# Attention over sixteen sequences on one core: projections three pairs ahead, denominators spread by DMA and normalised by GpSimd, values projected ahead of the last output product

## The chip, the cores and the metric

The kernel runs on one core of a Trainium2 chip. The metric is the time of one execution on the device in microseconds (us). Engines are named as the profile names them: PE is TensorE (PEld its weight loads), DVE is VectorE, ACT is ScalarE, POOL is GpSimd, and SP is the engine that issues nearly all DMAs here, in the order in which they are written.

## What is computed

The input x is 16 sequences of 512 tokens of 256 numbers, all fp32. The reference, cut down:

```python
x  = x_in
xn = layernorm(x)
# attention: 16 heads of 64, queries and keys through latents of 128
h   = layernorm(xn) * ln_scale + ln_bias
q, k, v = heads(h @ w_down_q.T @ w_up_q.T), heads(h @ w_down_kv.T @ w_up_k.T), heads(h @ w_down_kv.T @ w_up_v.T)
q, k = rope(q), rope(k)                     # pairs of neighbours turned by cos and sin
attn = softmax(q @ k.T / 8)                 # 512 x 512 for each head
a = (attn @ v) @ w_out.T + xn
# feed-forward: 8 experts, each takes the 1024 tokens with its best scores still free
f = xn + gelu(layernorm(xn) @ w1[e] + b1[e]) @ w2[e] + b2[e]
return x + a + f
```

## The kernel before

Three stages follow one another. The **layer-norm stage** takes four sequences at a time: DVE normalises into `zb[..., 0:D]`, ACT writes the part that is later added to the output (`2 * xn + x`) into `zb[..., D:2D]`, PE transposes and makes the experts' scores, and SP stores `zb`. The loads of the next four sequences (L90) wait for both halves (L96, L98). The **feed-forward stage** comes last and is not touched.

The **attention stage** is the long one. Its work runs over 16 sequences, and in each over 8 pairs of heads; the loop of each engine holds two sequences. The order on each engine is written out by hand and held together by counting semaphores. In pair p of a sequence, where g numbers the pairs through all sequences:

- **Projection and rotation of keys and queries, two pairs ahead.** PE projects k and q of pair p+2 into the PSUM bank `xb` (at_mixed). DVE multiplies by cos and sin (`rotate`, L940). SP swaps neighbouring partitions with two DMAs each (`cross`, L417 and L418; at_crossed). POOL adds (`sum_k` L1056, `sum_q` L1050). ACT rounds the sums to fp32r (`rounded`), DVE and POOL subtract for the low part (`k_rest` L924, `q_rest` L929 and, on POOL, L1043), and SP copies one half of the partitions to the other (`stack`, L431 and L432).
- **Row maxima, one pair ahead.** PE multiplies queries by keys of pair p+1 in four pieces (`mxs(0)` to `mxs(3)`, L546) into one bank pair, `mb`; DVE reduces each piece (`red(0)` to `red(3)`, L933) before PE may write the next.
- **Scores, exponentials, values, of pair p.** PE makes scores (L564, L565) into two ring buffers, ACT takes the exponential (L737), PE multiplies by the values (L575) into `po` and sums the exponentials with a matrix of ones (L587, `denominators`) into `xb`.
- **Normalising, of pair p-1.** DVE transposes the sums (L948), PE adds them (L594), DVE takes reciprocals (L952), transposes them back (L954) and multiplies `po` (`normalise`, L961) into `oT`, from which PE makes the output product after the eighth pair (`out_pair`, L615), again into `mb`. DVE adds that to `zr` (L1006), which signals `out_done`; SP then stores `zr` (L465).

The first thing of a sequence on PE is `values` (24 matrix products into the ring). `transpose_z` and `latents` of the next sequence stand in pairs 4 and 5. The expert routing is small DVE work between the pairs; in the last two sequences POOL also issues 64 indirect DMAs for it (L1063).

Waits that the steps below use, on PE and on DVE:

```python
                if j == 0 and p == 1:
                    pe.wait_ge(out_done, b + OUT0)          # mxs(0) in pair 0 of a sequence
...
                if not (isinstance(g, int) and g == 0):
                    dve.wait_ge(qr_ready if what == "q" else kr_ready, g)   # rotate of pair g: POOL's sum of pair g - 1
```

## Time and profile before

| | before |
|---|---|
| median of 3 runs | 3257.17 us (3253.25 to 3263.53) |
| the profiled execution | 3254.68 us, of which 3252.8 us is its span |
| PE busy | 2807.8 us, 86% of the span |
| DVE, ACT, POOL busy | 2105.6, 1174.9, 871.4 us |
| mean granted TensorE clock | 0.914 of full speed |
| layer-norm stage | from the start to 140 us |
| attention stage | from 140 us to about 2827 us |

A row of the timeline reads: start in us, duration in us, engine, line, operation, output and inputs, count, and in brackets the idle time of that engine just before it and what ended it. PE products overlap in their pipeline, so a row of several lasts a little less than the sum of single ones.

### The profile page before, as it was taken

The page shows a single profiled execution, that of the slowest core. Times are in us where ns is not written, and L with a number is a line of the kernel's source. Part 1 is how long each engine was busy: PE and PEld are TensorE (multiplying, and loading weights), DVE is VectorE, ACT ScalarE, POOL GpSimd, SP SyncE. Part 2 cuts the span into 40 slices and gives each one's busy share as a digit, 9 for nine tenths or more (in the row PEclk, how much of TensorE's full clock was granted, in tenths as well). Part 3 has the DMA queues.
Part 4 walks back from the last instruction along what each step waited for, and adds up shares of the span by engine and source line. Part 5 has one row for each costly group of instructions (what it writes and reads, how often), then busy time and mean ns, then how long its engine had stood idle before and what let it go on. Part 6 is the DMA issues. An engine that isn't in the chain of part 4 may idle for free. (4 is left out here: it accounts for less than half of the span.)

```text
span 3252.8 us, 43436 instructions
## 1 busy us (share of the span) xinstructions
PE 2807.8 (86%) x12978; PEld 1713.7 (53%) x12978; DVE 2105.6 (65%) x3174; ACT 1174.9 (36%) x1575; POOL 871.4 (27%) x657
## 2 busy tenths in 40 slices
PE   3579988998889888988898889888988887599998
PEld 1244545554545455545454545454545453388887
DVE  4468675867586758675867586758675545256665
ACT  3434343434343434343434343434343322133332
POOL 2122221212121212121213121312132433234433
PEclk8779999999999999999999999999999888799999
DMA  6322221222122212222222222222223322232431
GB/s 221 141 65 69 59 69 56 68 59 67 57 69 59 66 57 69 59 66 58 68 59 66 60 66 60 65 60 66 62 62 59 55 50 49 60 117 92 126 114 39
DMA packets 161957, 234.92 MB, mean 72 GB/s; under 512 B 34096, under 2 KB 79152, under 8 KB 161712
## 3 DMA queue, kind: packets, MB, share of 16 engines
q1 hardware_dynamic: 151344, 206.80, 22.2%
q0 software_dynamic: 10368, 25.21, 2.4%
q8 instruction: 110, 1.80, 0.2%
q14 instruction: 135, 1.11, 0.1%
HBM read 63.59 MB, written 33.59 MB: 30 GB/s over the span
## 5 line engine op out<-in xcount | busy, mean ns | idle before, releaser
L737 ACT ACTIVATE at_probs<-at_ring 128x1024 f32<-128x1024 f32 x512 | 525.4, 1026 | 777.9 <-PE at_ring L565 777.8
L933 DVE TENSOR_REDUCE at_mx<-at_maxima 128x2 f32<-128x1024 f32 x512 | 624.0, 1219 | 166.0 <-PE at_maxima L546 161.7
L575 PE MATMUL at_out<-at_probs,at_V 128*64 128x512 f32 x2048 | 624.9, 742 | 0.8 <-DVE at_oT L961 0.8
L546 PE MATMUL at_maxima<-at_kA,at_qC 128*128 128x512 f32 x1024 | 374.5, 449 | 210.7 <-DVE at_mx L933 171.7
L1056 POOL TENSOR_TENSOR at_kr<-at_rot,at_crossed 128x512 f32<-128x512 f32 x128 | 164.2, 1283 | 1308.1 <-DMA at_crossed<-at_rot 1308.1
L564 PE MATMUL at_ring<-at_qC,at_kA 128*128 128x512 f32 x1024 | 437.6, 427 | 27.1 <-issue 27.1
L565 PE MATMUL at_ring<-at_qD,at_kB 65*128 65x512 f32 x1024 | 423.6, 414 | 0.0
L546 PEld LDWEIGHTS at_maxima<-at_kA,at_qC 128*128 128x128 f32 x1024 | 181.0, 200 | 365.9 <-DVE at_mx L933 204.2
L575 PEld LDWEIGHTS at_out<-at_probs,at_V 128*64 128x64 f32 x2048 | 153.3, 166 | 396.4 <-issue 388.2
L940 DVE TENSOR_TENSOR at_rot<-at_mixed,at_turns 128x1024 f32<-128x1024 f32 x256 | 313.5, 1225 | 56.8 <-PE at_mixed L487 42.7
L924 DVE TENSOR_TENSOR at_kA<-at_kr,at_kA 64x512 fp32r<-64x512 f32 x256 | 204.8, 800 | 195.3 <-ACT at_kA L730 187.8
L727 ACT CAST at_qC<-at_qr 64x512 fp32r<-64x512 f32 x256 | 157.7, 616 | 417.3 <-POOL at_qr L1050 414.2
L1050 POOL TENSOR_TENSOR at_qr<-at_rot,at_crossed 128x512 f32<-128x512 f32 x128 | 162.0, 1266 | 346.2 <-DVE at_qD L929 295.3
L587 PE MATMUL at_mixed<-at_probs,ones 128*32 128x512 f32 x2048 | 246.2, 598 | 9.2 <-DVE at_rt_work L857 9.2
L564 PEld LDWEIGHTS at_ring<-at_qC,at_kA 128*128 128x128 f32 x1024 | 207.7, 203 | 77.3 <-issue 32.2
L1043 POOL TENSOR_TENSOR at_qD<-at_qr,at_qC 64x512 fp32r<-64x512 f32 x128 | 212.1, 1657 | 107.7 <-ACT at_kA L730 107.5
L565 PEld LDWEIGHTS at_ring<-at_qD,at_kB 65*128 65x128 f32 x1024 | 207.7, 203 | 43.4
L615 PE MATMUL at_maxima<-at_wo,at_oT 128*128 128x256 f32 x1024 | 228.9, 382 | 0.0
L615 PEld LDWEIGHTS at_maxima<-at_wo,at_oT 128*128 128x128 f32 x1024 | 192.0, 190 | 37.8 <-issue 13.0
L1274 PE MATMUL ff_ps_o<-ff_w,ff_hh 128*128 128x256 f32 x1536 | 201.8, 283 | 9.3 <-DVE ff_hh L1365 9.3
L1274 PEld LDWEIGHTS ff_ps_o<-ff_w,ff_hh 128*128 128x128 f32 x1536 | 197.5, 188 | 20.5 <-DVE ff_hh L1365 12.0
L948 DVE STREAM_TRANSPOSE at_rec<-at_mixed 128x512 f32<-128x512 f32 x128 | 91.8, 717 | 136.9 <-PE at_mixed L587 124.7
(163 smaller groups left out, 3479.4 us busy)
## 6 DMA issues: line engine op xcount, KB each, us to landing
at_crossed<-at_rot SPq DMA_DIRECT2D x512, 128.0 KB, 2.0
at_qC<-at_qC SPq DMA_DIRECT2D x256, 128.0 KB, 2.2
at_kB<-at_kA SPq DMA_DIRECT2D x256, 128.0 KB, 2.4
rows_scratch<-ln_zb SPq DMA_DIRECT2D x16, 1024.0 KB, 8.5
at_zr<-rows_scratch SPq DMA_DIRECT2D x32, 512.0 KB, 3.5
ff_raw<-in_w SPq DMA_DIRECT2D x16, 1024.0 KB, 8.0
ln_x<-in_x SPq DMA_DIRECT2D x16, 512.0 KB, 3.8
rows_scratch<-at_zr SPq DMA_DIRECT2D x16, 512.0 KB, 3.3
```

The lines of the kernel that those rows point to most:

```text
L546: last = T.matmul(mb[:, i], qC[:, par, head, q * P:(q + 1) * P], kA[:, par, head], start=True, stop=True)
L564: T.matmul(slot[:, head], kA[:, par, head, keys], qC[:, par, head], start=True, stop=False)
L565: last = T.matmul(slot[:, head], kB[0:DH + 1, par, head, keys], qD[0:DH + 1, par, head], start=False, stop=True)
L575: last = T.matmul(po[head * DH:(head + 1) * DH], V[:, kt, h * DH:(h + 1) * DH], probs[:, p % 2, kt, head], start=(kt == 0), stop=(kt == TQ ...
L587: last = T.matmul(xb[r:r + 32], t["ones"][:, 0:32], probs[:, p % 2, 2 * half + j, head], start=(half == 0), stop=(half == TQ // 2 - 1))
L615: last = T.matmul(mb[:, q // 2, (q % 2) * D:(q % 2 + 1) * D], oT[:, p, q * P:(q + 1) * P], wo[:, p], start=(p == 0 and q % 2 == 0), stop=( ...
L737: A.activation(probs[:, p % 2, kt], ring[ring_local(b, "S", p, kt) % 2][:], ACT.Exp, scale=SCALE).then_inc(ring_read, 1)
L924: V_.tensor_tensor(kA[o, par, head], kr[s], kA[s, par, head].bitcast(F32), ALU.subtract).then_inc(alo_ready, 1)
L933: V_.tensor_reduce(mx[:, 2 * j:2 * j + 2], mb[:], AX.X, ALU.max, negate=True).then_inc(m_read, 1)
L940: V_.tensor_tensor(rot[:, 0 if what == "q" else 1], xb[:].unsqueeze(1).broadcast_to([P, 2, S]), turns[:], ALU.mult).then_inc(x_read, 1)
L1043: G.tensor_tensor(qD[0:DH, p % 2, 0], qr[0:DH], qC[0:DH, p % 2, 0].bitcast(F32), ALU.subtract).then_inc(qlo_ready, 1)
L1274: last = T.matmul(acc(q), xx, ww, start=(f == 0 and m == 0 and q % 2 == 0), stop=(f == NF - 1 and m == 2), skip_group_check=True)
```

## The change

What it does, part by part:

1. `AHEAD = 3`: projections, rotations and crossings run three pairs ahead and not two. POOL's sums, ACT's rounding and the stacking stay where they were, two pairs ahead and one. `transpose_z` and `latents` move from pairs 4 and 5 to 3 and 4. `q_rest` on DVE moves from behind `red(2)` to behind `red(0)`.
2. The denominators no longer pass through DVE transposes and PE. ACT copies the sums out of `xb` (`sums_copied`). SP gathers four of their rows with four DMAs into 128 partitions of 4 numbers (`gather_sums`). DVE adds and takes reciprocals of 128x8 (`reciprocals`). SP writes them to DRAM (`rows_of_reciprocals`) and reads them back over all 128 partitions (`spread_reciprocals`).
3. ACT copies `po` to `oT` (`out_copied`), and POOL multiplies by `rec` there (`normalise`). PE's product with the values now waits for ACT's copy.
4. `values(b+1)` moves from the start of a sequence to the place ahead of the last `out_pair` of the one before.
5. ACT no longer writes the second half of `zb`. SP stores one half, the loads wait for DVE alone, and ACT makes the added part in pair 6 (`residual`: four activations) from x, which SP loads in place of that half.

```diff
-                    sp.wait_ge(sem["base_ready"], GB * i + k + 1)
-                    sp.sem_inc(sem["passed"], 1)
...
-                    sp.dma_start(t["rows_by_seq"][GB * i + k], zb[:, k]).then_inc(sem[f"stored{k}"], 16)
+                    sp.dma_start(t["rows_by_seq"][GB * i + k][:, :, 0:D], zb[:, k]).then_inc(sem[f"stored{k}"], 16)
...
+            def gather_sums(xs, g, p):
+                sp.wait_ge(rec_ready, g + REC0)
+                sp.wait_ge(x_read, x_at(xs, ("den", p)) + 1)
+                for r in range(4):
+                    sp.dma_start(den_col[:, r], den[32 * r:32 * r + 1].rearrange("o (p c) -> o p c", c=QC)).then_inc(den_gathered, 16)
+            def rows_of_reciprocals(g):
+                sp.wait_ge(rec_loaded, 16 * g + 16 * REC0)
+                sp.wait_ge(rec_ready, g + 1 + REC0)
+                sp.dma_start(t["rec_rows"].rearrange("h (p c) -> p h c", c=QC), rec_col[:]).then_inc(rec_row, 16)
+            def spread_reciprocals(g):
+                sp.wait_ge(o_done, g + O0)
+                sp.wait_ge(rec_row, 16 * (g + 1) + 16 * REC0)
+                sp.dma_start(rec[:], t["rec_rows"].unsqueeze(1).broadcast_to([2, DH, S])).then_inc(rec_loaded, 16)
...
                     if not last or p + 1 < PAIRS:
                         stack(g + 1, p + 1, 1)
-                    if not last or p + 2 < PAIRS:
-                        for what in ("k", "q"):
-                            cross(x_at(xs, (what, p + 2)), what, g + 2)
+                    if p:
+                        gather_sums(xs, g - 1, p - 1)
+                    if not last or p + AHEAD < PAIRS:
+                        cross(x_at(xs, ("k", p + AHEAD)), "k", g + AHEAD)
+                        cross(x_at(xs, ("q", p + AHEAD)), "q", g + AHEAD)
+                    if p:
+                        rows_of_reciprocals(g - 1)
+                        spread_reciprocals(g - 1)
...
-                values(b)
...
-                    if p == 3:
-                        den_merged(xs, PAIRS - 1)
+                    if p == PAIRS - 1 and not last:
+                        values(b + 1)
                     out_pair(b, p)
...
+            def sums_copied(xs, g, p):
+                act.wait_ge(x_full, x_at(xs, ("den", p)) + 1)
+                A.copy(den[:], xb[:]).then_inc(x_read, 1)
+            def out_copied(b, g, p):
+                act.wait_ge(pv_full, g + 1 + PV0)
+                A.copy(oT[:, p], po[:]).then_inc(o_copied, 1)
...
-                V_.transpose(rec[:], xb[:]).then_inc(x_read, 1)
...
-                V_.tensor_tensor(oT[:, p], po[:], rec[:], ALU.mult).then_inc(o_done, 1)
+            def reciprocals(g):
+                dve.wait_ge(den_gathered, 64 * (g + 1) + 64 * REC0)
+                V_.tensor_tensor(den_sum[:], den_col[:, 0::2], den_col[:, 1::2], ALU.add).then_inc(den_summed, 1)
+                V_.reciprocal(rec_col[:], den_sum[:]).then_inc(rec_ready, 1)
...
+            def normalise(g, p):
+                pool.wait_ge(rec_loaded, 16 * (g + 1) + 16 * REC0)
+                pool.wait_ge(o_copied, g + 1 + O0)
+                G.tensor_tensor(oT[:, p], oT[:, p], rec[:], ALU.mult).then_inc(o_done, 1)
```

On PE, at the end of a sequence, the output product (at_maxima from at_wo and at_oT; four rows are one pair of heads) is followed before the change by the values (at_ring from at_wv and at_cl):

```order
L615 MATMUL at_maxima<-at_wo,at_oT 128x256 x12
L593 REGISTER_ALU
L594 MATMUL at_mixed<-at_rec,merge 128x16
L615 MATMUL at_maxima<-at_wo,at_oT 128x256 x20
L491 ISA
L485 MATMUL at_ring<-at_wv,at_cl 128x512
L486 MATMUL at_ring<-at_wv,at_cl 128x512
...
L546 MATMUL at_maxima<-at_kA,at_qC 128x512 x2
```

and with the change the last four products stand behind the values, directly ahead of mxs(0) of the next sequence:

```order
L647 MATMUL at_maxima<-at_wo,at_oT 128x256 x28
L528 ISA
L522 MATMUL at_ring<-at_wv,at_cl 128x512
L523 MATMUL at_ring<-at_wv,at_cl 128x512
...
L524 MATMUL at_ring<-at_wv,at_cl 128x512
L647 MATMUL at_maxima<-at_wo,at_oT 128x256 x4
L573 ISA
L579 ISA
L580 ISA
L583 MATMUL at_maxima<-at_kA,at_qC 128x512 x2
```

The 24 products of the values thus move from between the last output product and mxs(0) to ahead of that product.

On POOL, one pair before the change is these rows (q_rest, sum_k, sum_q):

```order
L1043 TENSOR_TENSOR at_qD<-at_qr,at_qC 64x512
L1053 ISA
L1055 REGISTER_ALU
L1056 TENSOR_TENSOR at_kr<-at_rot,at_crossed 128x512
L1050 TENSOR_TENSOR at_qr<-at_rot,at_crossed 128x512
```

and with the change the product with the reciprocals stands behind the sums, ahead of the next pair's q_rest:

```order
L1085 TENSOR_TENSOR at_qD<-at_qr,at_qC 64x512
L1095 ISA
L1097 REGISTER_ALU
L1098 TENSOR_TENSOR at_kr<-at_rot,at_crossed 128x512
L1092 TENSOR_TENSOR at_qr<-at_rot,at_crossed 128x512
L1101 ISA
L1103 TENSOR_TENSOR at_oT<-at_oT,at_rec 128x512
```

On SP, one pair with the change ends with the two crossings, the reciprocals' way to DRAM and back, and then comes the stacking for the next pair:

```order
L418 DMA at_crossed<-at_rot 64x512
L419 DMA at_crossed<-at_rot 64x512
L457 DMA rec_scratch<-at_rec_col 128x2x4
L463 REGISTER_ALU
L465 DMA at_rec<-rec_scratch 128x1x512
L426 REGISTER_ALU
L430 ISA
L432 DMA at_qC<-at_qC 64x512
L433 DMA at_kB<-at_kA 64x512
```

Before it, the stacking followed the crossings directly; the wait at L463 is for the write to DRAM to have landed.

## Rows read from the trace of the kernel before

**Rows 1.** The page: busy time, share of the span and instructions of each engine

```profile
PE 2807.8 (86%) x12978; PEld 1713.7 (53%) x12978; DVE 2105.6 (65%) x3174; ACT 1174.9 (36%) x1575; POOL 871.4 (27%) x657
```

**Rows 2.** Timeline of PE, pair 7 of a sequence, then the output product

```profile
1452.09 0.73 PE L546 MATMUL at_maxima<-at_kA,at_qC 128*128 128x512 f32 x2
...
1461.21 0.85 PE L546 MATMUL at_maxima<-at_kA,at_qC 128*128 128x512 f32 x2 [1.92 <-DVE at_mx L933]
1461.99 4.31 PE L575 MATMUL at_out<-at_probs,at_V 128*64 128x512 f32 x12
...
1469.29 5.45 PE L615 MATMUL at_maxima<-at_wo,at_oT 128*128 128x256 f32 x24
...
1474.72 8.88 PE L615 MATMUL at_maxima<-at_wo,at_oT 128*128 128x256 f32 x40
```

**Rows 3.** Timeline of PE in pair 4 of the same sequence

```profile
1406.48 0.73 PE L546 MATMUL at_maxima<-at_kA,at_qC 128*128 128x512 f32 x2 [0.92 <-DVE at_mx L933]
1407.14 2.79 PE L575 MATMUL at_out<-at_probs,at_V 128*64 128x512 f32 x12
```

**Rows 4.** Timeline of DVE, the pair of rows 2

```profile
1452.85 1.23 DVE L933 TENSOR_REDUCE at_mx<-at_maxima 128x2 f32<-128x1024 f32 x1 [0.20 <-PE at_maxima L546]
...
1456.58 1.23 DVE L940 TENSOR_TENSOR at_rot<-at_mixed,at_turns 128x1024 f32<-128x1024 f32 x1
...
1459.94 1.22 DVE L933 TENSOR_REDUCE at_mx<-at_maxima 128x2 f32<-128x1024 f32 x1
1461.18 0.69 DVE L929 TENSOR_TENSOR at_qD<-at_qr,at_qC 64x512 fp32r<-64x512 f32 x1
```

**Rows 5.** Timeline of SP's DMA queue and of POOL, the same pair

```profile
1458.50 0.59 SPq L418 DMA_DIRECT2D at_crossed<-at_rot  x1
1458.33 1.28 POOL L1056 TENSOR_TENSOR at_kr<-at_rot,at_crossed 128x512 f32<-128x512 f32 x1 [9.24 <-DMA at_crossed<-at_rot]
```

**Rows 6.** DMA issues: form, count, KB each, us to landing

```profile
at_crossed<-at_rot SPq DMA_DIRECT2D x512, 128.0 KB, 2.0
...
ff_b<-in_b SPq DMA_DIRECT2D x8, 128.0 KB, 4.2
...
ff_idx<-order_scratch SPq DMA_DIRECT2D x8, 4.0 KB, 2.1
```

**Rows 7.** DMA traffic, 0 to 140 us in 40 slices

```profile
GB/s 67 32 200 362 404 345 263 0 2 157 154 163 362 408 408 145 0 118 182 152 309 407 410 220 0 47 252 150 232 411 407 298 0 0 0 0 170 371 385 274
```

**Rows 8.** Instructions by line with names and shapes: busy us, mean ns

```profile
L1043 POOL TENSOR_TENSOR at_qD<-at_qr,at_qC 64x512 fp32r<-64x512 f32 x128 | 212.1, 1657 | 107.7 <-ACT at_kA L730 107.5
...
L1038 POOL TENSOR_TENSOR at_hs<-at_h,at_hs 128x1024 fp32r<-128x1024 f32 x16 | 39.6, 2477 | 119.5 <-ACT at_hs L702 119.5
```

**Rows 9.** End of that sequence, where the loop turns: SP's queue, PE

```profile
1484.98 0.41 SPq L465 DMA_DIRECT2D rows_scratch<-at_zr  x1
1489.67 0.53 SPq L431 DMA_DIRECT2D at_qC<-at_qC  x1
...
1492.01 0.92 PE L546 MATMUL at_maxima<-at_kA,at_qC 128*128 128x512 f32 x2 [2.35 <-DMA at_qC<-at_qC]
```

**Rows 10.** End of the next sequence, inside the loop: PE, SP's queue

```profile
1638.55 8.88 PE L615 MATMUL at_maxima<-at_wo,at_oT 128*128 128x256 f32 x40
1650.03 0.50 SPq L431 DMA_DIRECT2D at_qC<-at_qC  x1
1652.96 0.73 PE L546 MATMUL at_maxima<-at_kA,at_qC 128*128 128x512 f32 x2
```

**Rows 11.** Layer-norm stage: one group of four on DVE, SP's queue to the end

```profile
56.99 5.26 DVE L147 TENSOR_SCALAR ln_zb<-ln_x,ln_mv,ln_rows 128x256 f32<-128x256 f32 x16 [0.44 <-POOL ln_rows L194]
60.37 8.90 SPq L90 DMA_DIRECT2D ln_x<-in_x  x4
...
127.01 3.49 SPq L103 DMA_DIRECT2D rows_scratch<-ln_zb  x4
140.10 0.39 SPq L407 DMA_DIRECT2D at_zr<-rows_scratch  x1
```

**Rows 12.** The indirect DMAs that POOL issues in the last two sequences

```profile
L1063 POOL DMA_INDIRECT order_scratch<-token_ids,at_rt_ge x64 | 67.1, 1049 | 19.2 <-issue 18.7 <-DVE at_kA L924 0.3
```

More of the change, by code:

```diff
@@ L362, in x_order @@
             for p in range(PAIRS):
-                ahead = p + 2 < PAIRS or kind != "odd_last"
-                order += [("k", p + 2), ("q", p + 2)] if ahead else []
-                order += [("sum", p - 1)] if p else []
+                ahead = p + AHEAD < PAIRS or kind != "odd_last"
+                order += [("k", p + AHEAD), ("q", p + AHEAD)] if ahead else []
                 order += [("total", p)] if kind in TOTALS and TOTALS[kind] + p < SUMS else []
@@ L368, in x_order @@
                 order += [("den", p)]
-            return order + [("sum", PAIRS - 1)]
+            return order
         ROUNDS = len(SHIFTS)
@@ L475, in _ @@
                         stack(0, 0, head)
+            for j, what in enumerate(("k", "q")):
+                cross(4 + j, what, 2)
             each_pair(sp, body)
@@ L622, in body @@
                 xs = x_uses(i, odd, last_two)
-                values(b)
                 for p in range(PAIRS):
                     g = PAIRS * b + p
-                    ahead = not last or p + 2 < PAIRS
+                    ahead = not last or p + AHEAD < PAIRS
                     nxt = not last or p + 1 < PAIRS
@@ L644, in body @@
                     mxs(2)
-                    if p:
-                        den_merged(xs, p - 1)
                     scores(b, g, p, 3)
-                    if p == 4 and not last:
+                    if p == Z_AT and not last:
                         transpose_z(b + 1, ring_at(b, "z"))
-                    if p == 5 and not last:
+                    if p == C_AT and not last:
                         latents(b + 1, ring_at(b, "c"))
@@ L680, in _ @@
             maxima_rows(0)
+            for j, what in enumerate(("k", "q")):
+                project(4 + j, what, 2, 0)
+            values(0)
             each_pair(pe, body)
@@ L730, in rounded, with residual @@
                 A.copy(kA[s, par, head], kr[s]).then_inc(hi_ready, 1)
+            def residual(b):
+                act.wait_ge(base_taken, b + 1)
+                act.wait_ge(res_loaded, 16 * b + 16)
+                for q in range(TQ):
+                    last = A.activation(zr[:, q], zr[:, q], ACT.Identity, bias=base[:, 1, q:q + 1], scale=base[:, 0, q:q + 1])
+                last.then_inc(base_ready, 1)
             def exps(b, g, p, kt):
@@ L761, in body @@
                         rounded(g + 2, p + 2, 1, None)
-                    if p == 4 and not last:
+                    if p == Z_AT and not last:
                         normed(b + 1, ring_at(b, "z"))
-                    if p == 5 and not last:
+                    if p == C_AT and not last:
                         latent(b + 1, ring_at(b, "c"), x_at(xs, ("q", PAIRS - 1)) + 1)
+                    sums_copied(xs, g, p)
+                    out_copied(b, g, p)
+                    if p == 6:
+                        residual(b)
             act.wait_ge(start, 1)
@@ L967, in body @@
                     g = PAIRS * b + p
-                    ahead = not last or p + 2 < PAIRS
+                    ahead = not last or p + AHEAD < PAIRS
+                    after = not last or p + 2 < PAIRS
                     nxt = not last or p + 1 < PAIRS
@@ L972, in turn @@
                         if ahead:
[L973 removed]
+                            rotate(x_at(xs, (what, p + AHEAD)), what, g + AHEAD)
                     def red(j):
@@ L984, in body @@
                     red(0)
+                    if nxt:
+                        q_rest(g + 1, p + 1)
                     turn("k")
@@ L988, in body @@
                     if p:
-                        reciprocals(xs, g - 1, p - 1)
-                        normalise(b, last, g - 1, p - 1)
+                        reciprocals(g - 1)
                     red(2)
@@ L1029, in _ @@
             k_rest(1, 1, 0)
+            for j, what in enumerate(("k", "q")):
+                rotate(4 + j, what, 2)
             each_pair(dve, body)
@@ L1077, in body @@
                         sum_q(g + 2)
-                    if p == 4 and not last:
+                    if p:
+                        normalise(g - 1, p - 1)
+                    if p == Z_AT and not last:
                         rest(hs[:, 1], h32[:], hs[:, 0], hhi_ready, b + 2, hlo_ready)
-                    if p == 5 and not last:
+                    if p == C_AT and not last:
                         rest(cl[:, 1], h32[:], cl[:, 0], chi_ready, b + 2, clo_ready)
```

167 lines of the change are left out of this document (83 added, 84 removed).

## The prediction

> **What bounds the kernel now.** The page comes first: PE is busy 86% of the span, far ahead of DVE at 65% [rows 1]. That says where to look and not what is worth what, because the attention stage is a ring of short waits. So I read one regular pair on PE and then on DVE. From mxs(0) of pair 7 to the first output product is 17.2 us, 1452.09 to 1469.29 [rows 2]. In it PE waits 1.92 us for DVE ahead of mxs(3), and behind that wait the twelve products with the values take 4.31 us. In pair 4 of the same sequence the wait is 0.92 us and the same twelve take 2.79 us [rows 3]: behind the longer wait they ran at half the clock, which is 1.5 us more. DVE's side: from the start of red(0) at 1452.85 to the end of red(2) at 1461.16 are 8.3 us [rows 4], of which 2.1 us lie between the end of the q rotation (1457.81) and red(2), where it takes reciprocals, transposes and normalises. DVE's order therefore sets the regular pair.
>
> The second place is the end of a sequence. PE ends the output product at 1483.60 [rows 2], and mxs(0) of the next sequence starts at 1492.01 [rows 9]; in the next one these are 1647.43 and 1652.96 [rows 10]. Between them stand the values, 5.5 us. SP's queue shows what mxs(0) needs: the stacking DMA goes out only at 1489.67 and 1650.03, because SP's order puts it behind the store that waits for out_done.
>
> **The change, part by part.**
>
> *DVE.* The two transposes, the reciprocal and the product go (2.1 us with their waits). About 0.4 us comes in their place (my estimate for two operations on 128x8, nearest the small ones of the routing), and q_rest, 0.69 us [rows 4], moves ahead of red(2). Red(0) to the end of red(2) becomes 8.3 - 2.1 + 0.4 + 0.7 = 7.3 us. From mxs(3) to the next pair PE needs 8.08 us less the 1.5 us of half clock, 6.6 us [rows 2, 3], and 0.76 us more to the next red(0) [rows 2, 4]. If nothing else waits, a pair is 7.3 + 6.6 + 0.7 = 14.6 us, 2.6 less than now. This holds only if the new work stays off the path.
>
> *The way of the reciprocals.* It does not. In pair g SP issues the q crossing, then the write of the reciprocals, waits until that has landed, and issues the spread. POOL's product with them stands ahead of q_rest, sum_k and sum_q of the next pair, and DVE's rotation for the pair after waits for exactly those sums. That closes a ring once per pair. From the end of the q rotation: 1.3 us until both crossings are issued (1457.81 to 1459.09) [rows 4, 5]; the write of 4 KB in small pieces 2.1 us, as the index load [rows 6]; the spread, L; the product on POOL 1.28 us, the same shape as sum_k [rows 5]; q_rest 1.66 us [rows 8]; sum_k 1.28 us; then the k rotation, red(1) and the q rotation, 3.7 us (1457.81 less 1452.85 and 1.23) [rows 4]; some 0.4 us for five semaphores. Sum: 11.7 us + L per pair.
>
> L is not in the trace: 256 KB, 128 rows of 2 KB, all read from two rows in DRAM. From below: a crossing of 128 KB over 64 partitions lands in 2.0 us [rows 6], and another 128 KB at 410 GB/s, the best rate of the layer-norm stage [rows 7], adds 0.3: 2.3 us. In between: the load of b2, 128 KB that repeats one row, lands in 4.2 us [rows 6]. From above: the source is written as 2 x 64 x 512 with the count of two outermost. If the work is dealt out to the 16 DMA engines by that count, two of them carry it, at 410 / 8 = 51 GB/s: 5.1 us, and 1.7 us fixed (the 2.0 less its 0.3 of data) make 6.8 us. Every wide transfer that the trace does show has 64 or 128 outermost on both sides, so its rates speak only for that form. I take the upper value, since this source is the only wide one here whose outermost count is two.
>
> The Trainium skill, DMA: Bandwidth & Descriptors, Rules for kernel authors, says that the slowest dimension with a count above one on either side sets how many engines a DMA uses, and that a count under 16 confines it to at most that many. No row here shows it; by it L would be the 6.8 us that the sum takes, without it nearer to 2.3 or 4.2.
>
> With L = 6.8 a regular pair is 18.5 us. SP issues the next stacking right behind the spread. If both use the same engines it lands just behind it as well, at 1.3 + 2.2 + 6.8 + 0.4 = 10.7 us after the q rotation; red(0) follows 0.8 us later, and with q_rest 5.6 us to the end of the q rotation: 17.1 us, a second ring under the first.
>
> *Pairs 3 and 4.* POOL's `rest` of 2.4 us [rows 8] stands behind its product and ahead of q_rest, so the ring grows to 20.9 us twice. The latents (2.8 us of PE) and ACT's longer queue are inside that.
>
> *End of a sequence.* The values now lie ahead of the last product, and between it and mxs(0) stands only the wait: 1483.60 to 1489.67 and 2.0 us of landing, 8.1 us where the loop turns [rows 9, 6]; 1647.43 to 1650.03 and 2.0 us, 4.7 us with the semaphore, inside it [rows 10]. Before, it was 2.35 us [rows 9] and nothing. That is 5.2 us per sequence lost, 78 us over 15 ends, whatever the pairs do. The long way of pair 7's own reciprocals costs nothing: seven output products (12.5 us) and the values cover some 17 us, and it needs about 16.
>
> *Sum of one sequence.* Pair 0 has no spread: 14.6. Pair 1 ends by the second ring: 17.3. Pairs 2, 5 and 6: 18.5 each. Pairs 3 and 4: 20.9 each. Pair 7 to the next red(0): 8.4 to the end of red(2) (the rotations come 1.1 us later in the ring) and 6.6, then 14.3 of output product, 5.5 of values, a wait of 6.4 as the mean of both kinds, 0.8: 42.0. Together 171.2 us. Now it is 160.95 us from mxs(0) to mxs(0) (1492.01 to 1652.96) [rows 9, 10], and 2.9 us more where the loop turns (8.4 against 5.5): 162.4. The change adds 8.8 us, 14 times: 123 us.
>
> *The last two sequences.* POOL issues 64 indirect DMAs, 1.35 us each with their gaps [rows 12], 5.8 us per pair. They now stand in the ring: 24.3 us. Before, part of them showed already; between nothing and 5.8 us in 14 pairs (81 us) I take 30 us.
>
> *Layer norm.* The loads of the next four sequences ran from 60.37 to 69.27 although DVE's rows were done at 62.25 [rows 11]; they waited for ACT's half. The last can go out about 6 us earlier, three times, 18 us, unless POOL and the score copies hold it. The last stores, 127.01 to 140.10, are half as large: 4 us. Together 22 us less (between 10 and 28).
>
> *Costed at nothing:* ACT's two copies and `residual`, some 1.8 us per pair on an engine busy 36% [rows 1], hidden under the products with the values; if ACT were late, PE's k projection would wait for `sums_copied`. The three extra projections' place in the prologue, hidden under the values.
>
> Total against the profiled execution: 3254.7 + 123 + 30 - 22 = 3386 us; the median shown is 2.5 us higher, so 3388 us.
>
> **The rivals.**
>
> 1. *Faster: the spread uses all engines.* For it: every wide DMA here lands in 2.0 to 4.2 us [rows 6]. With L = 2.3 the POOL ring is 14.0 us, under the 14.6 of DVE and PE. A sequence is then four pairs of 14.6, 16.4 and 17.4 in pairs 3 and 4, 17.0 in pair 5, and 40.9 at the end: 150.1, which is 12.3 less; 14 times 172, with 22 of layer norm and 10 at the end: 3053 us. Its point of decision: with 14 (6c + 60.2 - 162.4) as the gain or loss for a ring c, the two sides meet at c = 17.0, L = 5.3 us.
> 2. *The spread lands like the load of b2, 4.2 us.* Ring 15.9 us, a sequence about 155.7: 94 us less, with 22 and against 10: 3150 us.
> 3. *Fast spread, but the half clock stays.* A wait of some 1.2 us is left ahead of mxs(3), between the 0.92 us that did no harm and the 1.92 us that did [rows 2, 3]. If it costs 1.5 us in four pairs of 16 sequences, rival 1 ends at 3150 us too.
> 4. *Slower still:* small writes to DRAM, or the four gathers, queue with the spread on the same engines; each 1 us more in the ring is 84 us and more.
>
> **How the numbers follow.** The forecast, a spread near 6.8 us, has 0.62: no row excludes it, and the source's form speaks for it. Rival 1 has 0.17, rival 2 has 0.11, rival 3 has 0.07, rival 4 (above 3470 us) 0.03. The likeliest alone has 3300 to 3470 us (L from 5.9 to 7.7). The range for 8 in 10 has to take in rivals 2 and 3 and part of 1: 3070 to 3470 us. A measurement of this kernel tells 0.3% (10 us) from no change. Faster are rivals 1 to 3, less a little near the tie: 0.33; same 0.03; slower 0.64.
>
> **What would show it.** The issue list gives the spread's landing: near 7 us, or 2 to 4. POOL's product should wait for at_rec, and DVE's rotation for POOL's at_kr. PE's wait should have moved from mxs(3) to mxs(0). A regular pair should be near 18.5 us and a sequence near 171. The gap from the last output product to mxs(0) should be 8 and 5 us. The attention stage should begin near 118 us. A spread under 5 us makes the prediction wrong, with its sign.

## The result: 12.4% slower

| | before | changed |
|---|---|---|
| median | 3259.6 us (4 runs) | 3661.4 us (4 runs, 3656.9 to 3674.1) |
| ratio | | 1.124, 95% interval 1.121 to 1.128 |
| span of the profiled execution | 3252.8 us | 3662.9 us |
| mean granted clock of PE | 0.914 | 0.873 |

The forecast was 3388 us, 131 us more than before, with a range up to 3470. The sign was right; the time lies outside the range, and the loss is three times the forecast's. The first lines of the page, against [rows 1]:

```profile
span 3662.9 us, 45024 instructions
PE 2823.3 (77%) x12722; PEld 1809.6 (49%) x12722; DVE 1843.8 (50%) x2938; ACT 1317.2 (36%) x1831; POOL 986.9 (27%) x785
```

No engine's share of the span grew. PE has nearly the same work (256 small products fewer) and 410 us more span; DVE lost 262 us of work, and none of it shows in the time. The waits of the changed kernel, by engine, line and what ended them (us in total, times, longest), say who waits now:

```profile
POOL at_oT L1103 <- DMA at_rec<-rec_scratch: 1849.3, 128, 20.5
...
DVE at_mx L987 <- PE at_maxima L583: 760.1, 315, 14.3
PE at_maxima L583 <- DMA at_qC<-at_qC: 516.0, 107, 12.4
```

POOL waits for the spread in each of the 128 pairs, 14.4 us in the mean, and PE waits at mxs(0) for the stacking DMA. POOL's wait is not all loss: with the fast spread of experiment 1 it is still 10.5 us. The DMA issues (KB each, median us from issue to landing), against [rows 6]:

```profile
at_crossed<-at_rot SPq DMA_DIRECT2D x512, 128.0 KB, 2.0
at_qC<-at_qC SPq DMA_DIRECT2D x256, 128.0 KB, 6.5
at_kB<-at_kA SPq DMA_DIRECT2D x256, 128.0 KB, 6.4
...
at_zr<-in_x SPq DMA_DIRECT2D x16, 512.0 KB, 9.4
...
rec_scratch<-at_rec_col SPq DMA_DIRECT2D x128, 4.0 KB, 2.2
```

The crossings and the small write land as forecast. The stackings, behind the spread, take 6.5 us. Before, it was 2.2:

```profile
at_qC<-at_qC SPq DMA_DIRECT2D x256, 128.0 KB, 2.2
```

**One regular pair.** SP's queue, then POOL, PE and DVE (start, duration, engine, line, operation, in brackets the idle time before it), which answer to [rows 2 to 5]:

```profile
1709.37 0.59 SPq L419 DMA_DIRECT2D at_crossed<-at_rot  x1
1710.15 0.45 SPq L457 DMA_DIRECT2D rec_scratch<-at_rec_col  x1
1711.91 0.60 SPq L465 DMA_DIRECT2D at_rec<-rec_scratch  x1
1712.94 0.51 SPq L432 DMA_DIRECT2D at_qC<-at_qC  x1
...
1720.23 1.27 POOL L1103 TENSOR_TENSOR at_oT<-at_oT,at_rec 128x512 f32<-128x512 f32 x1 [13.74 <-DMA at_rec<-rec_scratch]
...
1720.63 1.22 PE L583 MATMUL at_maxima<-at_kA,at_qC 128*128 128x512 f32 x2 [3.83 <-DMA at_qC<-at_qC]
...
1707.45 1.23 DVE L994 TENSOR_TENSOR at_rot<-at_mixed,at_turns 128x1024 f32<-128x1024 f32 x1
...
1721.89 1.22 DVE L987 TENSOR_REDUCE at_mx<-at_maxima 128x2 f32<-128x1024 f32 x1 [5.71 <-PE at_maxima L583]
1723.03 1.47 DVE L983 TENSOR_TENSOR at_qD<-at_qr,at_qC 64x512 fp32r<-64x512 f32 x1
1724.54 1.23 DVE L994 TENSOR_TENSOR at_rot<-at_mixed,at_turns 128x1024 f32<-128x1024 f32 x1
...
1727.35 1.23 DVE L994 TENSOR_TENSOR at_rot<-at_mixed,at_turns 128x1024 f32<-128x1024 f32 x1 [0.41 <-PE at_mixed L524]
```

These rows close the ring. The q rotation of the pair before ends at 1708.68, the spread goes out at 1711.91, POOL starts its product 8.3 us later and PE mxs(0) 8.7 us later, and DVE rotates q until 1728.58. That is 19.9 us.

Two ways lead round it: over POOL's sums, and over the stacking and mxs(0). In these rows the second ends last: DVE waits 5.71 us for mxs(0) and then goes from red(0) over q_rest to the k rotation without waiting for POOL. So it is in most pairs. PE waits 516.0 us for the stacking, 107 times (above), and DVE's rotations wait for POOL in 44 of 256:

```profile
DVE at_rot L994 <- POOL at_kr L1098: 129.2, 44, 8.5
```

**Where the 410 us are.** The start of the transposed row maxima (L551 before, L588 after) marks each pair. Means over 12 sequences in the middle, in us; "3 to 4" is from the mark made in pair 3 to that in pair 4. The forecast's terms stand beside:

| | 7 to 0 | 0 to 1 | 1 to 2 | 2 to 3 | 3 to 4 | 4 to 5 | 5 to 6 | 6 to 7 | sum |
|---|---|---|---|---|---|---|---|---|---|
| before | 35.7 | 20.1 | 17.2 | 17.2 | 15.8 | 17.2 | 21.7 | 17.2 | 162.1 |
| forecast | 42.0 | 14.6 | 17.3 | 18.5 | 20.9 | 20.9 | 18.5 | 18.5 | 171.2 |
| changed | 42.5 | 14.8 | 19.8 | 20.6 | 24.5 | 19.9 | 22.9 | 20.4 | 185.4 |
| spread by heads | 42.5 | 14.8 | 15.6 | 15.8 | 23.0 | 18.3 | 17.8 | 15.6 | 163.5 |
| three ahead, old way | 35.9 | 18.9 | 18.1 | 16.0 | 24.2 | 23.1 | 19.1 | 17.6 | 172.9 |
| best | 35.2 | 14.7 | 15.6 | 15.7 | 17.9 | 18.3 | 16.6 | 15.4 | 149.4 |

By the same marks: 17 us less up to the first mark (170.7 for 187.8), 325 us more in the next 14 sequences, 102 us more from the first mark of the last sequence but one to the last output product (488.0 for 386.2), nothing in the feed-forward stage. Together 410. The forecast had 22 less, 123 and 30 more.

### The profile page after: what moved, and what is told of

It is laid out like the page before. It is cut to its first block and busy times, and to the rows that moved or that the text cites. A ratio compares the mean times of both kernels' runs of the same rounds, so it can differ in the third digit from the quotient of the medians.

```text
span 3662.9 us, 45024 instructions
## 1 busy us (share of the span) xinstructions
PE 2823.3 (77%) x12722; PEld 1809.6 (49%) x12722; DVE 1843.8 (50%) x2938; ACT 1317.2 (36%) x1831; POOL 986.9 (27%) x785
## 5 line engine op out<-in xcount | busy, mean ns | idle before, releaser
L583 PE MATMUL at_maxima<-at_kA,at_qC 128*128 128x512 f32 x1024 | 429.1, 507 | 563.0 <-DMA at_qC<-at_qC 516.0
L1103 POOL TENSOR_TENSOR at_oT<-at_oT,at_rec 128x512 f32<-128x512 f32 x128 | 162.7, 1271 | 1849.3 <-DMA at_rec<-rec_scratch 1849.3
L583 PEld LDWEIGHTS at_maxima<-at_kA,at_qC 128*128 128x128 f32 x1024 | 220.9, 239 | 725.4 <-DMA at_qC<-at_qC 513.9
L612 PE MATMUL at_out<-at_probs,at_V 128*64 128x512 f32 x2048 | 495.9, 605 | 0.0
L601 PE MATMUL at_ring<-at_qC,at_kA 128*128 128x512 f32 x1024 | 476.5, 465 | 8.9 <-issue 8.9
L602 PE MATMUL at_ring<-at_qD,at_kB 65*128 65x512 f32 x1024 | 469.1, 458 | 0.0
L994 DVE TENSOR_TENSOR at_rot<-at_mixed,at_turns 128x1024 f32<-128x1024 f32 x256 | 313.6, 1225 | 198.4 <-POOL at_kr L1098 129.2
L601 PEld LDWEIGHTS at_ring<-at_qC,at_kA 128*128 128x128 f32 x1024 | 245.0, 239 | 76.0 <-issue 10.4
L612 PEld LDWEIGHTS at_out<-at_probs,at_V 128*64 128x64 f32 x2048 | 124.2, 136 | 300.6 <-issue 293.0
L602 PEld LDWEIGHTS at_ring<-at_qD,at_kB 65*128 65x128 f32 x1024 | 238.0, 232 | 62.0
L1324 PEld LDWEIGHTS ff_ps_o<-ff_w,ff_hh 128*128 128x128 f32 x1536 | 197.5, 188 | 20.4 <-DVE ff_hh L1415 12.0
L1085 POOL TENSOR_TENSOR at_qD<-at_qr,at_qC 64x512 fp32r<-64x512 f32 x128 | 175.9, 1374 | 103.2 <-ACT at_kA L762 102.9
## 6 DMA issues: line engine op xcount, KB each, us to landing
at_rec<-rec_scratch SPq DMA_DIRECT2D x128, 256.0 KB
```

The costliest lines, as they stand in the source:

```text
L583: last = T.matmul(mb[:, i], qC[:, par, head, q * P:(q + 1) * P], kA[:, par, head], start=True, stop=True)
L601: T.matmul(slot[:, head], kA[:, par, head, keys], qC[:, par, head], start=True, stop=False)
L602: last = T.matmul(slot[:, head], kB[0:DH + 1, par, head, keys], qD[0:DH + 1, par, head], start=False, stop=True)
L612: last = T.matmul(po[head * DH:(head + 1) * DH], V[:, kt, h * DH:(h + 1) * DH], probs[:, p % 2, kt, head], start=(kt == 0), stop=(kt == TQ ...
L994: V_.tensor_tensor(rot[:, 0 if what == "q" else 1], xb[:].unsqueeze(1).broadcast_to([P, 2, S]), turns[:], ALU.mult).then_inc(x_read, 1)
L1085: G.tensor_tensor(qD[0:DH, p % 2, 0], qr[0:DH], qC[0:DH, p % 2, 0].bitcast(F32), ALU.subtract).then_inc(qlo_ready, 1)
```

## The experiments

Each ratio is to the kernel before, which ran on the same chip beside it.

**1. The spread, one DMA for each head.**

```diff
-                sp.dma_start(rec[:], t["rec_rows"].unsqueeze(1).broadcast_to([2, DH, S])).then_inc(rec_loaded, 16)
+                for h in range(2):
+                    sp.dma_start(rec[h * DH:(h + 1) * DH], t["rec_rows"][h:h + 1].broadcast_to([DH, S])).then_inc(rec_loaded, 16)
```

> The changed kernel with the spread of the reciprocals written as two DMAs, one for each head, so that the outermost count of each source is 64 and not 2. The bytes and the work are the same. Theory A (the spread is slow because its outermost count of two leaves it on few DMA engines): from its issue to POOL's product 2.5 to 4 us where the changed kernel has 7 to 9; the stacking DMAs behind it land in 2 to 3 us again where they took 6.5; a regular pair falls from 20.5 us to 15 or 16, and the kernel to between 3050 and 3200 us. Theory B (it is slow because all 128 rows are read from two rows of DRAM, whatever the form): nothing moves, 3640 to 3680 us. Theory C (the spread is a small part, and the four gathers and the small write ahead of it are what is late): a pair loses at most 2 us, 3450 us or more.

Measured: 3306.2 us, ratio 1.014 (1.010 to 1.017), 355 us less than the changed kernel for one line. From the spread's issue to POOL's product 3.8 us in the median where it was 8.2; the stacking lands in 2.5:

```profile
at_qC<-at_qC SPq DMA_DIRECT2D x256, 128.0 KB, 2.5
```

Theories B and C fall. A gave the landings and the regular pairs, and the time came out 106 us above its range: the interval 7 to 0 did not move, 3 to 4 fell by 1.5 us only, and the last two sequences stay long. What the DMA engines do is best seen at the end of a sequence, where nothing else moves. Windows of 1 us (busy of PE, PEld, DVE, ACT, POOL, PE's granted clock, mean busy share of the 16 DMA engines, GB/s), first the changed kernel, whose spread is issued at 1644.10:

```profile
1645.00:1646.00 1.00, 1.00 (x6) 0.88 (x5) 0.00 (x0) 0.00 (x0) 0.00 (x0) 1.00 0.07 6
1646.00:1647.00 1.00, 1.00 (x6) 0.88 (x5) 0.00 (x0) 0.00 (x0) 0.00 (x0) 1.00 0.13 51
...
1650.00:1651.00 1.00, 1.00 (x6) 0.82 (x5) 0.00 (x0) 0.00 (x0) 0.00 (x0) 1.00 0.13 49
1651.00:1652.00 1.00, 1.00 (x6) 0.78 (x6) 0.00 (x0) 0.43 (x1) 0.28 (x1) 1.00 0.01 4
```

and by heads, issued at 1627.93:

```profile
1628.00:1629.00 1.00, 1.00 (x7) 0.87 (x6) 0.00 (x0) 0.00 (x0) 0.00 (x0) 1.00 0.00 0
1629.00:1630.00 1.00, 1.00 (x6) 0.90 (x5) 0.00 (x0) 0.00 (x0) 0.00 (x0) 1.00 0.43 125
1630.00:1631.00 1.00, 1.00 (x7) 0.87 (x6) 0.00 (x0) 0.00 (x0) 0.00 (x0) 1.00 0.42 137
```

A share of 0.13 of 16 engines is two engines, for five us, at 49 to 51 GB/s, the rate and the time of the forecast. It is nearly the same in windows of 0.1 us, 0.10 to 0.17 from 1646 to 1651. By heads the mean over two us is 0.43, and that is no steady number of engines: in windows of 0.1 us it rises and falls again, with most of the engines at work in between.

```profile
1629.50:1629.60 0.10, 0.10 (x2) 0.10 (x1) 0.00 (x0) 0.00 (x0) 0.00 (x0) 1.00 0.42 164
...
1630.10:1630.20 0.10, 0.10 (x2) 0.10 (x1) 0.00 (x0) 0.00 (x0) 0.00 (x0) 1.00 0.89 307
...
1630.50:1630.60 0.10, 0.10 (x2) 0.09 (x1) 0.00 (x0) 0.00 (x0) 0.00 (x0) 1.00 0.42 143
```

The Trainium skill, DMA: Bandwidth & Descriptors, Rules for kernel authors, says that a slowest dimension with a count under 16 confines a DMA to at most that many engines: the trace agrees, two engines for a count of two.

**2. A control: two DMAs by columns, both with a count of two.**

```diff
+                for h in range(2):
+                    c = slice(h * S // 2, (h + 1) * S // 2)
+                    sp.dma_start(rec[:, c], t["rec_rows"][:, c].unsqueeze(1).broadcast_to([2, DH, S // 2])).then_inc(rec_loaded, 16)
```

> The changed kernel with the spread written as two DMAs of 256 columns each, both with the outermost count of two. A control for the one by heads: two DMAs as well, but the count stays two. Theory A: as slow as the changed kernel or slower (3640 to 3750 us), since both go to the same few engines and have twice the packets. Rival (it is the number of DMAs that helps, not the form): as fast as the one by heads.

Measured: 3777.7 us, ratio 1.156 (1.153 to 1.160); 9.1 us from issue to product. That is 28 us above the range given. Two DMAs don't help, the outermost count does.

**3. No spread at all.** The edit cuts it to `rec[0:2, 0:QC]` from `t["rec_rows"][:, 0:QC]`, with `rec` set to 1: the kernel leaves out the division by the sums, and every wait stays.

> The changed kernel with the spread cut to a DMA of 32 bytes, so the division by the sums is left out of the result while every wait stays. By the sum of the ring, 11.7 us + L with L near 2 us, it lies under the 14.6 us of DVE and PE: regular pairs of 14.6 to 15 us. Pair 3's end and the ends of a sequence stay as long as with the spread by heads (23.0 and 42.5 us), so 3250 to 3290 us in all. If regular pairs stay above 15.4 us, something other than the spread holds them.

Measured, one run: 3228.7 us, 21 us below the range given. From issue to product are 1.4 us, the intervals from 1 to 3 and from 6 to 7 are 14.2 to 14.7 us, 3 to 4 is 22.4 and 7 to 0 is 42.0. With the spread gone the free pair of the forecast, 14.6 us, appears. What stays long is above all those two intervals, then 4 to 5 (18.5) and 5 to 6 (16.5), and the last two sequences.

**4. The stacking ahead of the spread.**

```diff
                         stack(g + 1, p + 1, 0)
+                    if p >= 2:
+                        spread_reciprocals(g - 2)
...
                         rows_of_reciprocals(g - 1)
-                        spread_reciprocals(g - 1)
...
                 g = PAIRS * b + PAIRS - 1
+                spread_reciprocals(g - 1)
```

> The changed kernel, the spread slow as it is, but SP issues the next stacking of head 0 ahead of the spread and not behind it. It takes the wait for the stacking out and leaves POOL's wait for the spread. Theory (both ways round the ring are about as long, 11.7 + 8.2 = 19.9 us over POOL): nothing is gained, and the spread goes out 1.1 us later, so 3650 to 3760 us. Rival (the stacking behind the spread is what holds the pairs): the stacking lands in 2 to 3 us, and the kernel gains 1 us or more in each pair, under 3550 us.

Measured: 3785.9 us, ratio 1.157 (1.155 to 1.159), 26 us above the theory's upper bound. The stacking lands in 2.7 us. DVE's rotation now waits for POOL 633.8 us in 93 times, where it was 129.2 in 44, and the regular pairs take 21.1 to 21.8 us. From the write to the spread are 3.3 us in the median for 2.3, so by the sum of the ring over POOL a pair would be 11.7 + 1.0 + 8.0 = 20.7 us. So the two ways round the ring were equally long to about a microsecond, and taking one away uncovers the other.

**5. The values at the start of a sequence again**, with the slow spread (a) and by heads (b).

```diff
+                values(b)
                 for p in range(PAIRS):
...
-                    if p == PAIRS - 1 and not last:
-                        values(b + 1)
                     out_pair(b, p)
...
-            values(0)
```

(a) 

> The changed kernel with the values of a sequence at its start again, behind the last output product and not ahead of it; the spread stays slow. By my sum the move cost 5.2 us at each of 15 ends: 78 us less, near 3583 us. Rival: the values had been covering pair 7's own slow reciprocals, so the last output product now waits for POOL by as much, and the time stays within 15 us of the changed kernel.

(b) 

> The spread by heads and the values back at the start of a sequence. With the fast spread pair 7's own reciprocals are ready 11.3 us after their gathers are issued (1621.44 to 1632.77), inside the 12.35 us of seven output products, so nothing needs the values as a cover any more, while the wait of 5.6 us ahead of mxs(0) can be filled by them. Theory: an end of a sequence falls from 42.5 us to 37, the kernel from 3306 to between 3215 and 3245 us. Rival: the last output product waits for POOL by as much as the values covered, as they did where the spread was slow; then 3300 to 3335 us.

Measured: (a) 3688.5 us, ratio 1.129 (1.125 to 1.133): 27 us slower than the changed kernel, not 78 faster, and 12 us outside the rival's 15 either way. (b) 3209.7 us, ratio 0.983 (0.982 to 0.985), 97 us under the spread by heads and 5 under the range given; 7 to 0 falls from 42.5 to 35.1 us. In (a) PE's last output product waits for POOL's, 3.8 to 5.7 us at 14 ends and 14.4 at the last but one:

```profile
1830.92 12.35 PE L647 MATMUL at_maxima<-at_wo,at_oT 128*128 128x256 f32 x56
1849.01 3.78 PE L647 MATMUL at_maxima<-at_wo,at_oT 128*128 128x256 f32 x8 [5.73 <-POOL at_oT L1101]
```

In the changed kernel the gap stood behind the product, ahead of mxs(0), where the loop turns (answers to [rows 9]):

```profile
1655.53 1.89 PE L647 MATMUL at_maxima<-at_wo,at_oT 128*128 128x256 f32 x8
1665.87 1.22 PE L583 MATMUL at_maxima<-at_kA,at_qC 128*128 128x512 f32 x2 [8.45 <-DMA at_qC<-at_qC]
```

One piece of cover can hide one wait. With a slow spread there are two, and it makes no odds which is hidden; with a fast one the first is gone, and the values belong over the second.

**6. POOL's other work moved into its wait for the spread** (on the kernel by heads): the low part of hs, and the indirect DMAs, both ahead of the product.

```diff
-                    if p:
-                        normalise(g - 1, p - 1)
-                    if p == Z_AT and not last:
-                        rest(hs[:, 1], h32[:], hs[:, 0], hhi_ready, b + 2, hlo_ready)
...
                     if last_two:
...
+                    if p == Z_AT + 1 and not last:
+                        rest(hs[:, 1], h32[:], hs[:, 0], hhi_ready, b + 2, hlo_ready)
+                    if p:
+                        normalise(g - 1, p - 1)
```

> The spread by heads, and on POOL two pieces moved to where it waits for the spread anyway (9 to 10 us in each pair): the low part of hs out of pair 3's end to between the sums and the product of pair 4, and in the last two sequences the indirect DMAs from behind the product to ahead of it. Theory (POOL's own other work stands in the ring, and this is what the forecast took too small): the period that holds it falls from 23.0 us to 17 to 19, the sequence before last from 209 us to 180 or less, the kernel to between 3160 and 3220 us. Rival (pair 3 is long because ACT's copy of the sums stands behind the norm of the next sequence and PE makes the latents, not because of POOL): pair 3 gains 1 us at most, the last two sequences 20 us in all, 3270 us or more.

Measured: 3269.7 us, ratio 1.001 (1.000 to 1.003). That is 50 us above the theory's range, and at the rival's lower end, though not for its cause. Half right: 3 to 4 falls from 23.0 to 17.8 us, but the sequence before last rises from 209 to 228. Why 23.0: on POOL and DVE, with the spread by heads,

```profile
1547.19 2.38 POOL L1081 TENSOR_TENSOR at_hs<-at_h,at_hs 128x1024 fp32r<-128x1024 f32 x1 [0.84 <-ACT at_hs L735]
1549.53 1.73 POOL L1086 TENSOR_TENSOR at_qD<-at_qr,at_qC 64x512 fp32r<-64x512 f32 x1
1551.23 1.25 POOL L1099 TENSOR_TENSOR at_kr<-at_rot,at_crossed 128x512 f32<-128x512 f32 x1
```

```profile
1547.66 2.45 DVE L984 TENSOR_TENSOR at_qD<-at_qr,at_qC 64x512 fp32r<-64x512 f32 x1
1552.51 1.22 DVE L995 TENSOR_TENSOR at_rot<-at_mixed,at_turns 128x1024 f32<-128x1024 f32 x1 [2.40 <-POOL at_kr L1099]
```

The low part of hs starts late, because it waits for ACT; DVE's q_rest beside it takes 2.45 us for 0.69 [rows 4]; the rotation then waits 2.40 us for the sum behind both.

**7. The spread by heads, the values at the start and both moves on POOL together**, and ACT's two copies ahead of the norm in pair 3.

> The spread by heads, the values back at the start, POOL's two pieces moved, and on ACT in pair 3 the two copies ahead of the norm of the next sequence. If the gains add up: 3306 less 75 less 110 less some 15, so 3090 to 3150 us, faster than the kernel before by 3 to 5%. Rival: they cover the same waits, and it ends no lower than the better of the two parts, near 3190 us.

Measured: 3174.6 us, ratio 0.972 (0.970 to 0.974). That is 25 us above the range that adding up gave, and 15 under the rival. The last two sequences stay long (223 us the first of them). In them the small write of the reciprocals, issued behind four indirect DMAs, lands late, and the spread waits for it. SP's queue, and under it the view of the write's line in that stretch:

```profile
2568.99 0.45 SPq L457 DMA_DIRECT2D rec_scratch<-at_rec_col  x1
2581.53 1.12 SPq L466 DMA_DIRECT2D at_rec<-rec_scratch  x2
```

```profile
DMA to landing us min/median/max: 12.5/12.5/12.5
```

**8. The same, the indirect DMAs behind the product again.**

> As the kernel with all four parts mended, but the indirect DMAs of the last two sequences stand behind POOL's product again, as in the change. Ahead of it they made the small write of the reciprocals late: in the last sequences 10 us from the write's issue to the spread's, against 2.2 us elsewhere and 3.4 us where they stood behind the product. Theory (the write queues behind their scattered writes): the sequence before last falls from 223 us to 200 or less, the kernel from 3175 to between 3120 and 3150 us, 4% under the kernel before. Rival (their place doesn't matter): 3165 to 3185 us.

Measured: 3156.6 us, ratio 0.965 (0.963 to 0.967). The write goes through faster (in the last two sequences 3.2 us in the median from its issue to the spread's, for 10.4), but the sequence before last still takes 214 us where the theory had 200 or less, and the time is 7 us above its range.

**9. The indirect DMAs behind the attention loop**, in the changed kernel: `scatter_order(range(NT))` once, and no call in the pairs.

> The changed kernel with all 64 indirect DMAs of the last two sequences moved behind the attention loop. It shows what they cost inside the ring, and pays for them in the open: 64 times 1.3 us, 83 us. Theory: the sequence before last takes 184 to 188 us like the others (it took 232), the last one as well, together some 100 us less, less the 83: 3640 to 3655 us. Rival (the last sequences are long for the routing on DVE or the missing work ahead): the sequence before last stays above 220 us and the kernel goes to 3730 us.

Measured: 3641.1 us, ratio 1.118 (1.115 to 1.120). The sequence before last takes 184.3 us, the last 190.5 to its output product, for 231.9 and 256.0. So the indirect DMAs cost 113 us in the ring. In the open they cost 93: PE's wait between the last output product and the feed-forward stage, first in the changed kernel and then here,

```profile
3253.93 1.97 PE L1295 MATMUL ff_ps_z<-ident,ff_rows 128*128 128x128 f32 x8 [18.70 <-DMA ff_rows<-rows_scratch,ff_idx]
```

```profile
3234.85 1.97 PE L1293 MATMUL ff_ps_z<-ident,ff_rows 128*128 128x128 f32 x8 [111.82 <-DMA ff_rows<-rows_scratch,ff_idx]
```

of which POOL's issuing is 80.7 (3119.48 to 3200.21). The difference, 20 us, is what the medians show, and the time lies within the theory's range.

**10. The load of x in pair 7**, in the changed kernel: `if p == 5` on SP and `if p == 6` on ACT become `p == 7`.

> The changed kernel with the load of x for the residual moved from pair 5 to pair 7 (behind the last spread of the loop, where no stacking follows), and ACT's four activations with it. In the changed kernel the 512 KB of x are issued between the slow spread and the next stacking; the period that holds them is 22.9 us where its neighbours take 19.9 and 20.4, and the load itself takes 9.4 us. Theory: the period falls by 2 to 3 us and nothing is given back, 35 to 50 us in all, near 3620 us. Rival (that period is long because of the copies of the latents and not of x): no gain, 3650 to 3670 us.

Measured: 3635.7 us, ratio 1.116 (1.114 to 1.118). 5 to 6 falls from 22.9 to 20.6 us, 3 to 4 rises from 24.5 to 25.2, and a sequence takes 183.4 us for 185.4. It gives 26 us and not 35 to 50; the place was right, but something was given back.

**11. The fifth part alone** (layer norm and residual) on the kernel before.

> The kernel before with the fifth part of the change alone: ACT no longer writes the second half in the layer-norm stage, and makes it in pair 6 from x. By the forecast 22 us less (10 to 28), so 3238 us. The changed kernel's first row maxima came 17 us earlier than before, which says 3243 us if nothing is given back. Rival: the four activations in pair 6 and the copy on DVE cost a us in each sequence and take most of it back, 3250 us or more.

Measured: 3243.9 us, ratio 0.994 (0.991 to 0.996): 20 us less, as the theory had it.

**12. Parts one and five alone on the kernel before**, the denominators in their old way:

```diff
-                            rotate(x_at(xs, (what, p + 2)), what, g + 2)
+                            rotate(x_at(xs, (what, p + AHEAD)), what, g + AHEAD)
...
                     red(0)
+                    if nxt:
+                        q_rest(g + 1, p + 1)
                     turn("k")
```

> The kernel before with the first and the fifth part of the change alone (three pairs ahead with q_rest behind red(0), and the residual made in pair 6); the denominators keep their old way over DVE and PE, the values stay at the start. It tells what the detour over DRAM is worth. Theory (DVE's order sets the pair, as in the kernel before: red(0) to red(2) stays 8.3 us and grows by q_rest's 0.7): a regular pair of 16.5 to 17.5 us, the kernel within 3200 to 3270 us, slower than the version with the fast spread. Rival (three pairs ahead alone takes the wait away): under 3150 us, and the detour was needless.

Measured: 3413.8 us, ratio 1.044 (1.042 to 1.046), worse than either theory. A regular pair is 17.6 to 18.1 us, a little above the theory's 16.5 to 17.5; what neither had are 24.2 and 23.1 us in 3 to 4 and 4 to 5, for 15.8 and 17.2 before. There DVE shows the same as above, without any spread:

```profile
1632.86 2.47 DVE L938 TENSOR_TENSOR at_qD<-at_qr,at_qC 64x512 fp32r<-64x512 f32 x1
1637.70 1.23 DVE L949 TENSOR_TENSOR at_rot<-at_mixed,at_turns 128x1024 f32<-128x1024 f32 x1 [2.38 <-POOL at_kr L1071]
```

Rotating three pairs ahead while POOL still sums two ahead makes the rotation wait for a sum of the same pair, and POOL's long pieces come into DVE's path. Part one, with its moves of q_rest, `transpose_z` and `latents`, is a loss by itself: with part five, which alone gains 20 us, it is 4.4% slower. The detour, once its DMA is fast, pays for it: experiment 5b is this kernel with parts two and three and the spread by heads, and its ratio is 0.983 for 1.044, some 200 us less.

**13. The best**: number 8 with 9 and 10.

> The best version so far (spread by heads, values at the start, the low part of hs in POOL's gap, ACT's copies ahead of the norm; 3157 us) with the load of x in pair 7 and the indirect DMAs behind the loop. Its last two sequences with the end take 461 us where two regular ones and the end would be 324: theory 324 and 83 in the open, 54 us less; the load of x 2.5 us in 15 sequences, 38 us less: between 3050 and 3085 us. Rival: with the fast spread the load was no burden, and the time is 3095 to 3110 us.

Measured: 3059.6 us, ratio 0.940 (0.938 to 0.942), within the theory. A sequence takes 149.4 us. The sequence before last takes 146. Its first lines:

```profile
span 3059.8 us, 45250 instructions
PE 2610.9 (85%) x12722; PEld 1632.0 (53%) x12722; DVE 1858.7 (61%) x2938; ACT 1316.1 (43%) x1831; POOL 1010.9 (33%) x785
```

PE's busy time fell by 212 us against the changed kernel for the same products: with fewer waits between them its granted clock is 0.957 in the mean for 0.873.

## The prediction, step by step

- **The spread lies on two DMA engines:** right, shown by experiments 1 and 2, and so was its data time: 5.1 us at 49 to 51 GB/s. **L = 6.8 us:** too small. Alone it is 7.6 us (1644.10 to 1651.72): 1.9 us until data flows and 0.6 from its end to POOL, 2.5 for the 1.7 taken from the crossings. Among other DMAs the median is 8.2.
- **Ring of 11.7 us + L:** right in its length. 11.7 + 8.2 = 19.9, measured 19.8 to 20.6 in the regular intervals; by heads 11.7 + 3.8 = 15.5, measured 15.6 and 15.8. The first step that failed is the size of L, and with it the 18.5 us of a regular pair: 1.4 us in each of six intervals, 14 times, 118 us of the missing 279. With L mended the forecast would have been 3506 us, so this step does not explain the miss alone.
- **"DVE's rotation for POOL's at_kr"**, given as a sign, came in only 44 of 256 rotations, 129.2 us. The ring that ends last in most pairs is the second one.
- **Second ring, 17.1 us:** there, and as long as the first, 19.9. Besides L it was short by 0.5 us in mxs(0), for which PE was granted half its clock (0.50 from 1720 to 1724; 1.26 us to red(0) for 0.8), and 1.1 us between red(0) and the end of the q rotation (q_rest 1.47 us beside POOL, 0.41 us of waiting for PE).
- **Pairs 3 and 4, 2.4 us for POOL's `rest`:** the sum of both was 41.8, measured 44.4 with L's 2.8 in it; the split was wrong. It bites in 3 to 4, where ACT's queue, which was costed at nothing, also makes PE's projection wait 1.16 us for `sums_copied` (with the spread by heads); experiment 6 takes 5.2 us off it by moving one operation.
- **The load of x** had no term: it goes out behind the spread and ahead of a stacking. 2.3 us in its interval (experiment 10), some 30 us; moving it gained 26.
- **End of a sequence, 42.0 us and gaps of 8.1 and 4.7:** 42.5, and about 8.4 and 5.1. **That the move of the values loses 78 us:** wrong. The interval is right as a sum, but undoing the move gave 27 us more, since without the values the last product waits up to 5.7 us for POOL. The loss is there once the spread is fast: 7.4 us at each end (experiment 5b). **"Costs nothing" for pair 7's own reciprocals** held in 14 sequences but for 0.75 us in one of them. The last but one has a wait of 6.6 us, and the last, where no values follow, 23.07:

```profile
3196.03 12.36 PE L647 MATMUL at_maxima<-at_wo,at_oT 128*128 128x256 f32 x56
3231.45 3.78 PE L647 MATMUL at_maxima<-at_wo,at_oT 128*128 128x256 f32 x8 [23.07 <-POOL at_oT L1103]
```

Most of that belongs to the indirect DMAs. The last spread, issued among them, takes 20.9 us to POOL's product (3209.20 to 3230.14); in experiment 9, without them, the same wait is

```profile
3119.35 3.68 PE L647 MATMUL at_maxima<-at_wo,at_oT 128*128 128x256 f32 x8 [3.93 <-POOL at_oT L1103]
```

- **The last two sequences, 30 us:** wrong by 72. Some 47 of the 102 us are what every sequence lost (23.3 twice), which the sum had left out for these two; the other 55 are put down to the indirect DMAs, which now stand in the ring. Experiment 9 shows their whole cost there, 113 us; part of that showed before the change too.
- **Layer norm, 22 us less, attention from near 118 us:** 17 to 18 us less (z goes out at 122.20, before at 140.10 [rows 11]), 20 in the run of that part alone.
- **Rivals 1 to 3** did not come; rival 1's sum, tried by experiment 1, was 253 us too low (3053 for 3306): 13.4 us in each sequence (half of them in 3 to 4, 23.0 for its 16.4), and 54 us more in the last two where it had 10 less. **Rival 4**, given 0.03 above 3470 us, is what came in the time. Its own mechanism had a part: the stackings and x queue with the spread, though the write is no later than forecast outside the last two sequences (2.2 us for 2.1).

Together: 279 us missing = 202 in the 14 sequences, 72 in the last two, 5 in layer norm. Of the 202, 118 are L and some 30 the load of x. The rest is a sum of pieces between 2.2 us too little in 3 to 4 and 2.4 too much in 4 to 5. The 118 and the 72 are worked out from the traces; of the load of x an experiment shows 26. So the path over the spread was right, and what failed are terms of the sum: L too small, the load of x and ACT's queue at nothing, the indirect DMAs at 30 us.

What stays open: of the indirect DMAs' 113 us, how much is POOL's time in issuing them and how much the DMAs of others that land late among them (the write 12.5 us, a spread 20.9); and why the fixed time is 2.5 us where a crossing has 1.7. Neither was tried apart.

## What to carry to other kernels

Write the source and the destination of a wide DMA so that the outermost count is large: here one line was worth 355 us. When a detour closes a ring once per step, each us in it counts in every step, so the landing of its DMA is to be taken from a transfer among others and not from one alone, and everything that stands on the same queue or engine inside the ring (a load of something else, a subtraction of 2.4 us, an indirect DMA) is a term of its own. A cover hides one wait: before moving it, list the waits at both places, and whether the last turn of the loop has the cover at all.

## What the runs showed of the hardware

- A DMA of 256 KB whose source counts 2 outermost runs at 49 to 51 GB/s with nothing beside it, the share of two of 16 engines; with 64 outermost, in two DMAs, it runs at 125 to 137 GB/s over two us and at up to 307 in a window of 0.1 us. DMAs issued behind the slow form wait: the stackings landed in 6.5 us for 2.2.
- DVE's subtraction from SBUF to SBUF of 64x512 takes 2.45 us beside a long subtraction on POOL and 0.69 us alone [rows 4]; POOL's goes from 1.27 to 1.73 us.
- A write of 4 KB to DRAM landed 12.5 us after its issue behind four indirect DMAs to DRAM, and in 2.2 us elsewhere.
